# Routing the last two batches singly, moving the slots of the pair ahead of them, and squaring the last stage in pairs

**Profile.** How to read it: one execution, slowest core, us unless ns; L and a number is a source line. 1 busy time by engine, 2 the same in 40 slices (tenths; PEclk the granted TensorE clock), 3 DMA queues, 4 the chain that set the end, 5 groups by cost and what they waited for, 6 DMA issues and landing times. The chain is left out here.

```text
span 712.6 us, 13172 instructions
## 1 busy us (share of the span) xinstructions
PE 629.8 (88%) x3412; PEld 399.2 (56%) x3412; DVE 552.5 (78%) x1182; ACT 528.2 (74%) x1410; POOL 470.9 (66%) x489
## 2 busy tenths in 40 slices
PE   6599999999999999999999566849999999999394
PEld 3244445454455445454544234637999999989232
DVE  6888799878978887898889875936788888878045
ACT  5658899889989888998899324525777778776167
POOL 5053455786876966876858684576777777777491
PEclk9799999999999999999999875779999999999798
DMA  7524762663464356336634613223333333332296
GB/s 259 173 72 109 174 170 62 145 153 71 119 149 110 87 131 157 91 94 149 150 84 109 149 45 105 84 75 90 92 102 93 108 95 94 97 87 74 66 389 253
DMA packets 60402, 87.55 MB, mean 123 GB/s; under 512 B 9946, under 2 KB 30085, under 8 KB 60332
## 3 DMA queue, kind: packets, MB, share of 16 engines
q1 hardware_dynamic: 51100, 69.77, 36.3%
q0 software_dynamic: 8704, 16.93, 8.5%
q10 hardware_dynamic: 528, 0.02, 0.0%
HBM read 25.70 MB, written 24.29 MB: 70 GB/s over the span
## 5 line engine op out<-in xcount | busy, mean ns | idle before, releaser
L1232 POOL TENSOR_TENSOR Sv<-Sv,qs 128x512 f32<-128x512 f32 x128 | 158.5, 1272 | 68.1 <-DVE Sv L592 65.8
L1325 POOL DMA_INDIRECT expert_results<-w x144 | 144.0, 1000 | 53.4 <-issue 45.6
L1240 POOL DMA_INDIRECT routed_rows<-tr,slot x128 | 125.5, 981 | 65.3 <-issue 35.3
L592 DVE TENSOR_TENSOR_SCAN Sv<-bank,kv 128x512 f32<-128x512 f32 x128 | 146.0, 1201 | 1.5
L338 PE MATMUL bank<-Sv,red 128*128 128x512 f32 x256 | 131.2, 620 | 15.2 <-POOL Sv L1232 14.6
L526 PE MATMUL bank<-w,kv 128*128 x576 | 89.3, 292 | 0.0
L486 PE MATMUL bank<-thi,w1hi 128*128 128x256 f16 x288 | 80.8, 281 | 3.9 <-DVE tlo L872 3.9
L488 PE MATMUL bank<-tlo,w1hi 128*128 128x256 f16 x288 | 80.9, 281 | 0.0
L487 PE MATMUL bank<-thi,w1lo 128*128 128x256 f16 x288 | 80.9, 281 | 0.0
L1156 ACT ACTIVATE thi<-bank,ns 128x256 f16<-128x256 f32 x72 | 34.1, 474 | 61.6 <-PE bank L476 59.9
L526 PEld LDWEIGHTS bank<-w,kv 128*128 128x128 f32 x576 | 76.9, 194 | 2.1
(11 more groups left out here) (223 smaller groups left out, 1288.8 us busy)
## 6 DMA issues: line engine op xcount, KB each, us to landing
kv<-vw SPq DMA_DIRECT2D x128, 256.0 KB, 5.7
w<-routed_rows SPq DMA_DIRECT2D x72, 130.0 KB
Y<-expert_results SPq DMA_DIRECT2D x16, 512.0 KB, 9.9
tr<-tr SPq DMA_DIRECT2D x16, 256.0 KB, 2.7
out_dram<-X SPq DMA_DIRECT2D x16, 256.0 KB, 4.0
expert_results<-w POOLq DMA_INDIRECT x144
routed_rows<-pad SPq DMA_DIRECT2D x16, 130.0 KB, 3.6
w<-in_L_ffn_mlp_w_dram SPq DMA_DIRECT2D x1, 2048.0 KB, 17.8
```

What stands on the lines that cost most here:

```text
L592: dve.tensor_tensor_scan(Sv[:, v], B_D[:], kv[:, v], 0.0, ALU.mult, ALU.add).then_inc(s_scan, 1)
L1232: pool.tensor_tensor(Sv[:, v], Sv[:, v], qs[:, b % 2], ALU.mult).then_inc(s_qS, 1)
L1240: pool.indirect_dma_start(rows, bass.IndirectOffsetOnAxis(ap=slot[:, g % 2, h * C + c, k:k + 1], axis=0), tr[:, r, c, k, :], None).then_in ...
L1325: pool.indirect_dma_start(results, bass.IndirectOffsetOnAxis(ap=G[:, t % DEPTH, h, P + 1:W].bitcast(I32), axis=0), yw[:, t % RING, h], Non ...
```

**Timings so far.**

| what | before |
|---|---|
| time, median of 3 | 714.24 us (713.0 to 714.88) |
| profiled execution | 714.34 us, span 712.6 us |
| TensorE busy | 629.8 us (88%) |
| VectorE busy | 552.5 us (78%) |
| ScalarE busy | 528.2 us (74%) |
| GpSimd busy | 470.9 us (66%) |
| granted TensorE clock, mean | 0.946 |
| last query product of GpSimd ends, scatters of batches 12 and 13 go on | 421.53 us |
| centring of the second expert weights on VectorE | 429.19 to 434.00 us |
| first limit of the tile loop on VectorE | 449.56 us |
| last results of the tile loop scaled by ScalarE | 661.77 us |
| last stage, first products | 672.16 us |
| last stage, first squares on ScalarE | 682.32 us |
| DMA from 685 to 700 us | 386 to 404 GB/s |

**Reference program.**

```python
def attn(x):                      # x: (16, 512, 128), 16 heads of 8
    c = silu(causal_conv(x @ W_qkv.T, conv_w))          # four taps
    q, k, v = split(c)            # q, k are l2-normalized per head
    beta = sigmoid(x @ W_b.T); g = -exp(A_log) * softplus(x @ W_a.T + dt_bias)
    # scan over the tokens, per head
    S = S * exp(g_t) + outer(k_t, v_t * beta_t);  o_t = q_t @ S
    return (rms(o) * silu(x @ W_z.T)) @ W_out.T
def ffn(x):
    t = x * rsqrt(mean(x * x) + eps) * norm_scale
    top_v, top_i = top_k(t @ gate_w + gate_b, 2); w = softmax(top_v)
    for e in range(8):
        h = swiglu(t @ mlp1_w[e] + mlp1_b[e])           # 512 columns in two interleaved halves
        acc += w[:, e:e+1] * (h @ mlp2_w[e] + mlp2_b[e])
    return x + acc
x = x + layernorm(attn(layernorm(x)))
x = x + layernorm(ffn(layernorm(x)))
```

**Modification.** Batches 14 and 15 form routing groups of one batch each. The slots of batches 12 and 13 are assigned behind the last scans instead of in front of them, and GpSimd's scatters of batch 12 follow the query products. The pass `full_tiles` moves ahead of the last batch, and the centring of the second expert weights behind the last assignment. Second products alternate between two PSUM banks from the first tile on (before: from tile 11 on). There are 71 tiles instead of 72. In the last stage the first eight products of the token's own part are issued ahead of the stage's start, the later ones three batches ahead instead of six, and ScalarE takes the roots of two batches at once, except for the last two. In `choose`, `mark`, `assign` and `positions` every `[:]` of a routing buffer has become `[:, cut]`; most of those lines are left out.

```diff
-    TILES = TOP * SLOTS + E
+    TILES = TOP * SLOTS + E - 1
...
+            GROUPS = [(b, b + 1) for b in range(0, NB - 2, 2)] + [(NB - 2,), (NB - 1,)]
+            PAIRS = NB // 2 - 1
+            ROUTED = len(GROUPS)
+
+            def group_of(b):
+                return b // 2 if b // 2 < PAIRS else PAIRS + b % 2
+
+            def cut_of(g):
+                first = GROUPS[g][0] % 2 * C
+                return slice(first, first + C * len(GROUPS[g]))
             B_X, B_G, B_L = (B_C0, B_C1), (B_K, B_D), (B_N, B_O)
-            ONE_BANK = 11
+            BIASES_AT = 10
+            FREE_AT = BIASES_AT - 2
             PARTS = ((0, FULL), (FULL, TILES))
 
             def bank_y(t):
-                return B_T if t >= ONE_BANK and t % 2 else B_W
+                return B_T if t % 2 else B_W
 
             def landed(t):
...
-                        if b == TAIL - 1:
-                            pe.wait_ge(s_slot, NB // 2 - 1)
...
-                    def positions(g, e, of):
+                    def positions(g, of):
+                        cut = cut_of(g)
+                        n = cut.stop - cut.start
                         pe.wait_ge(s_mask, g + 1)
-                        pe.wait_ge(s_lgs, e + 1)
-                        marks = flat(mask[:])
-                        to = of[:, POS:POS + CC * E]
+                        marks = flat(mask[:, cut])
+                        to = of[:, POS:POS + n * E]
                         pe.matmul(to, tri[:], marks, start=True, stop=True, skip_group_check=True)
-                        for c in range(1, CC):
-                            pe.matmul(to[:, c * E:], ones_b[:], marks[:, 0:(CC - c) * E],
+                        for c in range(1, n):
+                            pe.matmul(to[:, c * E:], ones_b[:], marks[:, 0:(n - c) * E],
                                       start=False, stop=True, skip_group_check=True)
-                        total = of[:, POS + CC * E:POS + (CC + 1) * E]
-                        for c in range(CC):
...
-                            positions((k - 3) // 2, e, B_W)
+                            pe.wait_ge(s_lgs, e + 1)
+                            positions((k - 3) // 2, B_W)
                         if valid(k):
...
-                            positions(NB // 2 - 2, e, B_T)
+                            pe.wait_ge(s_th, NB)
+                            positions(PAIRS - 1, B_C0)
...
-                            pe.wait_ge(s_th, NB)
+                            pe.wait_ge(s_slot, PAIRS)
...
-                            pe.wait_ge(s_scan, HD * NB)
+                            pe.wait_ge(s_slot, PAIRS + 1)
...
                             pe.wait_ge(s_x1, NB)
-                        elif t < ONE_BANK:
-                            pe.wait_ge(m["m_yw"], t)
-                        elif t == ONE_BANK:
-                            pe.wait_ge(m["m_bias_s"], 2)
...
-                            pe.wait_ge(s_slot, NB // 2)
+                            pe.wait_ge(m["m_yw"], FREE_AT)
...
                     load_expert(0)
                     transposes(1)
                     load_expert(1)
+                    pe.wait_ge(s_scan, HD * NB)
+                    positions(PAIRS, B_D)
                     pe.wait_ge(s_w1, E)
                     pe.wait_ge(s_w1l, E)
                     first_product(0)
                     t_transposes(TAIL)
                     logits(TAIL, B_T)
                     first_product(1)
-                    positions(NB // 2 - 1, TAIL, B_T)
+                    pe.wait_ge(s_lgs, NB)
+                    positions(PAIRS + 1, B_T)
                     transposes(2)
                     load_expert(2)
...
                             load_expert(k + 1)
-                        if k == 10:
+                        if k == BIASES_AT:
                             biases(1)
+
+                    pe.wait_ge(m["m_lo"], TILES)
+                    pe.wait_ge(m["m_glu"], TILES)
+                    pe.wait_ge(m["m_u"], TILES)
+                    pe.wait_ge(m["m_yw"], TILES)
+                    for b in range(8):
+                        pe.matmul(bank[b][:], ident[:], u3(b * C, C), start=True, stop=False)
...
                     def choose(g):
+                        cut = cut_of(g)
+                        dve.wait_ge(s_lgs, GROUPS[g][-1] + 1)
...
                     def assign(g, of):
+                        cut, batches = cut_of(g), GROUPS[g]
+                        n, r = C * len(batches), batches[0] % RT
+                        both = tr[:, r:r + len(batches)].rearrange("p b c k w -> p (b c) k w")
                         dve.wait_ge(s_p0, g + 1)
-                        then(dve.tensor_scalar(wa[:], p0[:], 1.0, None, ALU.add))
-                        then(dve.reciprocal(wb[:], wa[:]))
-                        for b in (r, r + 1):
-                            after(dve, s_sent[b], 16 * C * TOP * (2 * g // RT))
-                        dve.tensor_copy(both[:, :, 0, P], wb[:])
-                        dve.tensor_tensor(both[:, :, 1, P], wb[:], p0[:], ALU.mult)
-                        then(dve.tensor_copy(both[:, :, :, P + 1].bitcast(I32), dest[:]))
-                        then(dve.tensor_scalar(dest[:], dest[:], float(CC), None, ALU.add))
+                        then(dve.tensor_scalar(wa[:, cut], p0[:, cut], 1.0, None, ALU.add))
+                        then(dve.reciprocal(wb[:, cut], wa[:, cut]))
+                        for b in batches:
+                            after(dve, s_sent[b % RT], 16 * C * TOP * (b // RT))
+                        dve.tensor_copy(both[:, :, 0, P], wb[:, cut])
+                        dve.tensor_tensor(both[:, :, 1, P], wb[:, cut], p0[:, cut], ALU.mult)
+                        then(dve.tensor_copy(both[:, :, :, P + 1].bitcast(I32), dest[:, cut]))
+                        if g < PAIRS:
+                            then(dve.tensor_scalar(dest[:], dest[:], float(CC), None, ALU.add))
...
+                        if k == TAIL - 1:
+                            full_tiles()
...
                     product(TAIL, 0)
                     scan(TAIL, 0)
                     scan(TAIL, 1)
-                    full_tiles()
-                    assign(NB // 2 - 2, B_T)
                     update(TAIL - 1)
                     product(TAIL, 1)
                     product(TAIL, 2)
                     product(TAIL, 3)
                     for v in range(2, HD):
                         scan(TAIL, v)
+                    assign(PAIRS - 1, B_C0)
                     take_logits(TAIL - 1, B_W)
                     first_table()
                     gate(TAIL)
-                    centre_experts()
-                    copy_biases(0)
+                    choose(PAIRS)
+                    mark(PAIRS)
                     update(TAIL)
                     rows_low(0)
+                    copy_biases(0)
+                    assign(PAIRS, B_D)
                     rows_low(1)
+                    take_logits(TAIL, B_T)
+                    choose(PAIRS + 1)
+                    mark(PAIRS + 1)
+                    assign(PAIRS + 1, B_T)
+                    centre_experts()
                     dve.wait_ge(m["m_bias_s"], 1)
                     lift(0)
-                    take_logits(TAIL, B_T)
-                    choose(NB // 2 - 1)
-                    mark(NB // 2 - 1)
-                    assign(NB // 2 - 1, B_T)
...
                     second_norm(TAIL)
+                    shares(PAIRS)
                     rows_high(0)
                     third_norm(TAIL)
                     rows_high(1)
                     third_deviations()
                     tokens(TAIL)
                     tokens_T(TAIL)
-                    shares(NB // 2 - 1)
+                    shares(PAIRS + 1)
...
                     def scatter(b, first=0, end=C):
-                        r, g, h = b % RT, b // 2, b % 2
-                        pool.wait_ge(s_slot, g + 1)
+                        r, h = b % RT, b % 2
+                        pool.wait_ge(s_slot, group_of(b) + 1)
                         pool.wait_ge(s_copy[r], 16 * (b // RT + 1))
...
                     query_product(TAIL, 0)
                     query_product(TAIL, 1)
-                    scatter(TAIL - 3, 0, 1)
                     shift(TAIL - 1)
-                    scatter(TAIL - 3, 1, 2)
                     for v in range(2, HD):
                         query_product(TAIL, v)
-                    scatter(TAIL - 3, 2, C)
+                    scatter(TAIL - 3)
                     scatter(TAIL - 2, 0, 2)
                     shift(TAIL)
                     scatter(TAIL - 2, 2, C)
...
-            AHEAD = 6
+            AHEAD = 3
+            TOGETHER = [(b, b + 2) for b in range(0, NB - 2, 2)] + [(NB - 2, NB - 1), (NB - 1, NB)]
...
-                    for b in range(8):
-                        own(b)
...
+                    for g, (first, end) in enumerate(TOGETHER):
+                        for b in range(first, end):
```

(126 more changed lines are left out.)

**Outcome.** Run time went down by 3.0%.

| what | before | after |
|---|---|---|
| time, median | 713.79 us (713.0 to 714.88, 4 runs) | 692.13 us (691.58 to 692.47, 4 runs) |
| span of the profiled execution | 712.6 us | 689.9 us |
| GpSimd: start of the first send | 471.70 us | 460.63 us |
| GpSimd: start of the last send | 667.87 us | 650.10 us |
| from the last send's start to the end | 44.7 us | 39.8 us |

The ratio is 0.9695, 95% interval 0.9678 to 0.9712: 21.7 us less. The two spans differ by 22.7 us, and three stretches on GpSimd's clock add up to it. The first send starts 11.1 us earlier. From there to the last send it takes 189.5 us instead of 196.2, 6.7 us less. What follows is 4.9 us shorter.

The account below looks back on a forecast made before the run. The prediction took a chain through GpSimd, from the last batches' routing through scatters to sends, to bound the kernel. It summed 714.2 - 20 (expert stage) - 4 (last stage) = 690 us and took 691, range 684 to 702.

Parts of the forecast that it names:

- the chain of scatters on GpSimd: From the last batches' routing on: a 6.85 us slot wait and sixteen scatters to 471.70 us hold back the first send.
- The term for the expert stage: Tile loop and sends: first send near 459 us, 71 tiles of 2.64 us, end near 647 to 649 us, minus 20.
- the two banks: Second products in early tiles: from some 3.15 us to 2.64 us a tile, counted inside the minus 20.
- the roots in pairs: Last stage: pairing halves the small root steps, but 12.6 MB at about 390 GB/s bound the stage.
- tile 8 wait for nothing: TensorE's 10.4 us wait for tile 8's rows, which need result 0 landed, was to vanish.
- the other side: GpSimd still scatters until 471 us and the centring delays the tile loop by 4.8 us: 718 us; chance of slower 0.02.
- 5 us off the front of the scans: Table pass and assignment, 402.36 to 407.73 us, leave the last scans' front; scans and tail come some 5 us earlier.
- counted 4 us: Last stage: eight products of X's part move into the drain, first squares some 4 us earlier; 4 us counted, not 7.

**Why the prediction was right, and which of its steps were wrong.**

The forecast was 691 us (684 to 702); the kernel took 692.13 us, against 713.79 before. The main cause was named: the chain of scatters on GpSimd that holds back the first send. The term for the expert stage was too large by 2.2 us, and two smaller parts of the change, the two banks and the roots in pairs, were given no weight of their own though the runs that undo them were slower.

**The cause.** Before the change GpSimd waited 6.85 us for the slots of the last pair of batches, ended its scatters at 471.4 us and then sent the first result. Tile 8's rows wait for that result, and TensorE stood 10.4 us for them. Afterwards GpSimd scattered without a gap from 418.19 us and sent first at 460.63 us, 11.1 us earlier, and its last send started 17.8 us earlier, at 650.10 us. Two runs show that this chain decides when the expert stage gets going. With the scatters of batch 14 held back until the slots of batch 15 were there, and nothing else changed, the first send came 6.3 us later and the kernel took 699.45 us, 6.6 us more. With TensorE's and VectorE's tile loop started 5.7 us earlier instead, the kernel took 693.21 us, no less: TensorE waited 6.2 us for tile 8. The forecast had tile 8 wait for nothing; after the change TensorE still stood 1.5 us for it. Further on it is TensorE that sets the pace: from 500 to 642 us it was busy for 139.96 of 142 us.

**The expert stage's minus 20.** The forecast had the scatters end near 457 to 459 us, the first send come near 459 us and the sends end near 647 to 649 us, 20 us earlier than before. The scatters ended at 460.3 us and the sends at 651.1: 17.8 us earlier. Three terms missed. The assignment behind the scans took 4.0 us (413.86 to 417.90) and not the 2.7 us that it took before the change (405.16 to 407.82), since two of its steps fell on GpSimd's last query products; so the scatters began at 418.19 us and not at about 416. A scatter took 1.33 us and not 1.27. And a tile took 2.69 us from send to send (189.5 us over 70.5 intervals) and not 2.64, over 3 us in all. The miss would have been larger had the forecast followed its own terms: 459 us and 71 tiles of 2.64 us make 646.4 us, 22 us less than before, and it wrote 647 to 649 and 20. Its figure for the other side, 718 us, doesn't follow from its terms either: 714.2 and 4.8 make 719.0.

**The slots behind the scans.** The forecast took 5 us off the front of the scans, and they did start 5.0 us earlier (407.15 against 412.16 us). With only the assignment of batches 12 and 13 put back in front, and four of GpSimd's scatters with it, the kernel took 696.53 us, 4.2 us more. The table pass was hardly a cost of its own: it took 2.88 us in front of the scans while GpSimd's query products ran, and 0.42 us elsewhere; with it gone and the assignment back in front, the assignment's first step took 2.62 us in its place, and the scans began at 411.47 us.

**Two banks.** The forecast said that a second PSUM bank for the second products only brings early tiles from 3.15 to 2.64 us, within the sum, and gave it no weight. With one bank put back up to tile 10 the kernel took 696.21 us, 4.2 us more; its profiled execution, the fastest, was only 2.6 us above the kernel after, and 2.2 us of that lies before the last send. The time lost in early tiles isn't made up, since GpSimd needs 2.58 us for the two sends of a tile and TensorE 2.64 us for the tile. Ahead of that run at most 0.7 us more was expected: the start of the sends was right (460.37 us), but slack was assumed behind it.

**The last stage.** The forecast counted 4 us, from first squares 4 us earlier because of the eight products moved ahead. The stretch behind the last send became 4.9 us shorter, but in part by another route. The first squares came 7.6 us behind the stage's start (661.85 against 654.25 us) instead of 10.2, 2.6 us earlier, as GpSimd only began on the first loaded results 4.2 us into the stage. With the eight products back inside, the kernel took 691.84 us, no more than with them ahead. With roots taken singly again it took 693.91 us, 2.1 us more (ratio 0.9725, interval 0.9702 to 0.9748, which overlaps the 0.9678 to 0.9712 of the changed kernel, so that the size is uncertain). The forecast had written off the pairing as bounded by the loads. In that run the chain that ended last went through ScalarE, as before the change; with roots in pairs it went through loads and TensorE's products. What remained right is that the loads leave little room: from 658 to 685 us DMA moved 387 to 405 GB/s.

**How it adds up.** At the first send 11.1 us: 3.4 us for the slots behind the scans and 6.3 us for the split pair, by the two runs that undo them; 1.4 us is not isolated. From first to last send 6.7 us: 2.6 us for the tile that is gone, which is two sends at 1.29 us and wasn't tried alone; 2.5 us for two banks (191.9 against 189.5 us in the run with one bank); 1.6 us is not isolated. TensorE's clock is a candidate for it: behind the wait of 10.4 us before the change the granted clock was 0.50 (1.2 GHz) from 475 to 480 us and 0.81 from 480 to 485 us, while after the change it was 1.00 (2.4 GHz) from 455 to 500 us. But with the tile loop started 5.7 us earlier it also fell to 0.50, from 465 to 470 us, and from first to last send it still took only 189.2 us, so that a cost is not shown. Behind the last send 4.9 us: by the traces 1.4 us goes with the eight products put back and 1.7 us with single roots. The other 1.8 us is open: it may need both at once, or belong to the later products of the token's own part, issued three batches ahead instead of six, which wasn't tried alone. The expert stage was overestimated by 2.2 us and the last stage underestimated by 0.9 us. That the total is closer than its terms is luck.

**What to carry to other kernels.**

Follow a late wait to the engine that issues in order ahead of it. Here TensorE's wait for rows was caused by 16 scatters queued in front of the first result's send, and those by a wait for slots of a pair; holding the first half of the pair back until the second was ready cost 6.6 us, and starting TensorE 5.7 us earlier brought nothing. Where two engines need nearly the same time per tile, a delay that no wait takes up is paid in full: the 2.5 us that one bank cost in early tiles stayed to the last send, while TensorE's later start went into the wait for tile 8. Before giving a gain in a pipelined last stage to one of two edits, undo each: an edit that moves the first output need not move the last by as much.

**What was not expected of the hardware.**

Small VectorE steps stretch when they meet GpSimd's products on 128x512 numbers. Before the change the table pass took 2.88 us against 0.42 us after it. Its row ends at 405.24 us, just behind the second of the two products beside it:

```profile
402.46 2.49 POOL L1232 TENSOR_TENSOR Sv<-Sv,qs 128x512 f32<-128x512 f32 x2
```

With the assignment back in front of the scans its first step took 2.62 us against 0.16 us before the change, and ended with the second product too (404.63 and 404.59 us). After the change the same assignment still had two stretched steps, 0.77 and 0.95 us, each of which ended with a product (at 414.60 and 415.83 us):

```profile
413.86 0.77 DVE L706 TENSOR_SCALAR wa<-p 128x8 f32<-128x8 f32 x1
414.66 0.20 DVE L707 RECIPROCAL wb<-wa 128x8 f32<-128x8 f32 x1
414.90 0.95 DVE L710 COPY tr<-wb 128x8 f32<-128x8 f32 x1
415.77 0.16 DVE L711 TENSOR_TENSOR tr<-wb,p 128x8 f32<-128x8 f32 x1
```

The scans, which take one input from a PSUM bank, kept 1.2 us all along. The Trainium skill ("SBUF — State Buffer", Who interferes with whom) says that VectorE's copy, cast and tensor_scalar steps can run in modes that take a pair of ports shared with GpSimd, that whoever issues first gets the pair for the whole instruction and the other "fully blocks", and that a VectorE step with two inputs in SBUF contends with a GpSimd step that reads SBUF. The traces agree as to which steps are stretched: the copy, the tensor_scalar step and the table pass with its two inputs in SBUF last until a product has ended, while the reciprocal took 0.20 us beside a product. The steps of 0.77 and 0.95 us began while a product was running. Those of 2.88 and 2.62 us are reported to begin 0.1 us ahead of the first product, so that these two do not show that the later one waits. A few numbers per partition are thus no cheap step in front of a scan, if GpSimd is at work then.
